# Order of two transfers in SyncE's queue: block inverse and growth factors

**Profile.** One profiled execution on the slowest core, in us unless ns is written; L12 is line 12 of the kernel. 1 busy time (PEld: TensorE's weight loads), 2 busy tenths in 40 slices (PEclk: granted clock), 3 DMA queues, 4 the chain that ended last, 5 costly groups with the idle time before them and its releaser, 6 DMA issues.

```text
span 2026.8 us, 39342 instructions
## 1 busy us (share of the span) xinstructions
PE 1956.5 (97%) x13642; PEld 1663.8 (82%) x13642; DVE 1318.2 (65%) x2953; ACT 915.3 (45%) x2571; POOL 851.1 (42%) x2221
## 2 busy tenths in 40 slices
PE   5789999999999999999999899999999999999999
PEld 3578888888888888888888788888888888887887
DVE  6777878787878787777876445555555444447442
ACT  4565656465655556555655522222323232324211
POOL 2466767676766676666767310001112011111111
PEclk8999999999999999999999999999999999999999
DMA  4133443544354534444433224333443534303441
GB/s 133 45 84 93 94 99 83 95 82 98 85 109 81 97 83 99 87 98 87 98 80 90 77 60 93 83 84 73 99 90 71 116 83 95 94 4 129 149 156 63
DMA packets 386870, 183.21 MB, mean 90 GB/s; under 512 B 249328, under 2 KB 367984, under 8 KB 384624
## 3 DMA queue, kind: packets, MB, share of 16 engines
q1 hardware_dynamic: 353488, 176.68, 36.9%
q10 hardware_dynamic: 33184, 4.01, 1.3%
HBM read 134.21 MB, written 46.40 MB: 89 GB/s over the span
## 4 chain that ended last, share of the span: by engine, by line
PE 63%; issue 12%; POOL 11%; DVE 6%; DMA 5%; ACT 1%; SPq 1%; ACTq 1%; POOLq 0%; DVEq 0%
PE bank L352 16%; PE bank L354 16%; PE bank L353 16%; POOL V L1808 4%; POOL prod L1806 4%; PE bank L588 2%; PE bank L599 2%; DMA VT<-v_dram 2%; PE bank L615 2%; PE bank L567 2%; PE bank L486 2%; PE bank L577 1%; POOL y_out L1862 1%; DMA A_in<-a_dram 1%; DMA decb<-dec_dram 1%
## 5 line engine op out<-in xcount | busy, mean ns | idle before, releaser
L1806 POOL TENSOR_TENSOR prod<-A_in,V 128x60 f32<-128x60 f32 (+24 forms) x992 | 301.9, 304 | 248.0 <-DMA A_in<-a_dram 177.6
L1808 POOL TENSOR_TENSOR V<-V,prod 128x60 f32<-128x60 f32 (+24 forms) x992 | 312.5, 315 | 77.7
L1138 ACT ACTIVATE hid<-bank,bias 128x512 f32<-128x512 f32 x128 | 88.3, 690 | 455.2 <-PE bank L354 453.4
L1852 POOL TENSOR_TENSOR ffn_w_lo<-ffn_raw,ffn_w_hi 128x1024 fp32r<-128x1024 f32 x32 | 77.9, 2437 | 468.8 <-ACT ffn_w_hi L1128 464.8
L1592 DVE TENSOR_TENSOR h_lo<-hid,h_hi 128x512 fp32r<-128x512 f32 x128 | 91.2, 713 | 265.7 <-ACT h_hi L1145 265.7
L1606 DVE SCALAR_TENSOR_TENSOR gate_acc<-bank,rw,gate_acc 128x512 f32<-128x512 f32 x240 | 177.5, 748 | 58.8 <-PE bank L354 58.8
L352 PE MATMUL bank<-ffn_w_hi,h_hi 128*128 128x512 f32 x512 | 199.3, 389 | 1.2 <-DVE h_lo L1592 1.0
L352 PE MATMUL bank<-xn_hi,ffn_w_hi 128*128 128x512 f32 x512 | 200.3, 391 | 0.0
L354 PE MATMUL bank<-xn_hi,ffn_w_lo 128*128 128x512 f32 x512 | 199.3, 389 | 0.0
L353 PE MATMUL bank<-xn_lo,ffn_w_hi 128*128 128x512 f32 x512 | 199.2, 389 | 0.0
L354 PE MATMUL bank<-ffn_w_hi,h_lo 128*128 128x512 f32 x512 | 199.2, 389 | 0.0
(11 more groups left out here) (226 smaller groups left out, 5058.5 us busy)
## 6 DMA issues: line engine op xcount, KB each, us to landing
E<-eg_dram SPq DMA_DIRECT2D x64, 256.0 KB, 6.4
A_in<-a_dram SPq DMA_DIRECT2D x32, 512.0 KB, 3.9
og_dram<-og SPq DMA_DIRECT2D x64, 256.0 KB, 2.2
ffn_raw<-w SPq DMA_DIRECT2D x32, 512.0 KB, 4.0
og_x<-og_dram SPq DMA_DIRECT2D x256, 64.0 KB, 2.6
ogT_dram<-og_y SPq DMA_DIRECT2D x64, 256.0 KB, 2.4
og_in<-ogT_dram SPq DMA_DIRECT2D x16, 1024.0 KB, 5.2
decb<-dec_dram SPq DMA_DIRECT2D x120, 128.0 KB, 4.1
```

The costliest lines, as they stand in the source:

```text
L1138: act.activation(hid[:, i % 2, :], bank[i % 4][:, :], ACT.Gelu_apprx_tanh, bias=bias1[:, k, f * NF + ft:f * NF + ft + 1]).then_inc(S_["gel ...
L1806: pool.tensor_tensor(prod[:, 0:m, 0:n], column, V[:, vb, 0:m, j:j + 1].to_broadcast([P, m, n]), MUL).then_inc(S_["product"], 1)
L1808: pool.tensor_tensor(V[:, vb, 0:m, j + 1:B32], V[:, vb, 0:m, j + 1:B32], prod[:, 0:m, 0:n], ADD).then_inc(S_["solve_step"], 1)
L1852: pool.tensor_tensor(fw[m, "lo", n % 2][:, :], raw[:, i % 2, :], fw[m, "hi", n % 2][:, :].bitcast(f32), SUB).then_inc(S_["ffn_lo"], 1)
```

**Old kernel.**

| what | value |
|---|---|
| median of 3 runs | 2023.52 us (2019.7 to 2023.94) |
| profiled execution | 2028.57 us, its span 2026.8 us |
| TensorE (PE) busy | 1956.5 us, 97% of the span |
| VectorE (DVE) busy | 1318.2 us, 65% |
| ScalarE (ACT) busy | 915.3 us, 45% |
| GpSimd (POOL) busy | 851.1 us, 42% |
| DMA | 183.21 MB, mean 90 GB/s |
| chain that ended last | PE 63%, issue 12%, POOL 11%, DVE 6%, DMA 5% |
| load of E, issue to landing | median 6.4 us |

**Task.**

```python
xn = _layernorm(x)
# attention: projections, causal convolution, then per token and head
def step(S, inp):
    qt, kt, vt, gt, bt = inp
    S = S * jnp.exp(gt)[..., None, None]
    v_adj = (vt - jnp.einsum('bhk,bhkv->bhv', kt, S)) * bt[..., None]
    S = S + kt[..., None] * v_adj[..., None, :]
    o = jnp.einsum('bhk,bhkv->bhv', qt, S)
    return (S, o)
# feed-forward: the two experts with the largest summed router score
h = jax.nn.gelu(jnp.einsum('nd,kdf->knf', x, w1s) + b1s[:, None, :])
y = jnp.einsum('knf,kfd->knd', h, w2s) + b2s[:, None, :]
out = jnp.einsum('nk,knd->nd', rw, y)
# result
x = x + s * _silu(out)
```

**Change tried.** SyncE issues the four loads of the block inverse before the two loads of the next block's growth factors; they stood between these two. The waits of each load, the sizes and all other engines are as before.

```diff
                 if now:
                     load_blocks(st)
+                if turned:
+                    load_inverse(st - 1)
                 if ahead:
                     load_growth(st + 1, 0)
-                if turned:
-                    load_inverse(st - 1)
-                if ahead:
                     load_growth(st + 1, 1)
```

More of the change, by code:

```diff
@@ L2005, in attention_step @@
                     load_blocks(st)
-                if ahead:
-                    load_growth(st + 1, 0)
                 if turned:
@@ L2010, in attention_step @@
                 if ahead:
+                    load_growth(st + 1, 0)
                     load_growth(st + 1, 1)
```

**Outcome.** The kernel now needs 1.6% more time.

| what | before | after |
|---|---|---|
| median | 2023.73 us (2019.7 to 2029.62, 4 runs) | 2056.87 us (2055.63 to 2057.96, 4 runs) |
| ratio, 95% interval | | 1.0162 [1.0145, 1.0179] |
| profiled execution, its span | 2028.57 us, 2026.8 us | 2056.04 us, 2053.9 us |
| TensorE busy | 1956.5 us | 1965.0 us |
| load of E, issue to landing, median | 6.4 us | 7.1 us |

The change makes the kernel slower by 33 us, 1.6%. The instructions and the bytes moved to and from HBM are the same, and so is TensorE's granted clock (0.99 over the span in both). The landing time of E in the table is a median over both halves; that of the first half alone, which is the one that moves behind VT, was 5.9 us before and 5.7 us after.

The account below looks back on a forecast made before the run. It took TensorE, nearly without a break in attention, to wait only on VectorE's fixed order. To the kernel before it added 15 us for E's lateness and nothing for VT: 2038 us, between 2021 and 2056 us.

Parts of the forecast that it names:

- VT gains no time of issue: SyncE's queue: VT's loads wait for the stored inverse anyway, so they can start at most 0.1 us sooner.
- E's first load goes out some 2.5 us later: SyncE's queue: the load of E's first half goes out after VT's loads, at about 1030.7, some 2.5 us later.
- the state update's idle time absorbs a part: VectorE: the scan ends 2.5 us later, 0.85 us idle absorbs a part, the update comes some 1.6 us late.
- the lateness is swallowed: VectorE, step looked at: transposes already waited 1.56 us for VT, so the update's lateness is just swallowed.
- bound of 34 us: TensorE: lateness of up to 1.6 us passed on in 21 blocks where E was waited for, at most 34 us.
- The term of 15 us: TensorE: somewhat less than half of 34 us, for its own projections in between and later loads perhaps landing faster.
- VT's earlier landing is worth about nothing: VectorE's transposes: nothing gained for the eight VT waits, 11.0 us in all.
- The rival that the loads behind VT's, of decay factors and weights, are what costs: SyncE's queue: rival from the follow-up experiments; these late loads cost the time, not E's wait; no chance given.

**Why the prediction was right in its direction and wrong in its size.**

The main cause of the measured 33 us: the first load of E is issued 2.8 us later in each step (4.70 against 1.92 us after the store, median), because SyncE now stands at the wait for the stored inverse and then issues four loads of some 0.45 us each before it. VectorE's scan waits for this landing (94.2 us in 30 waits, before 20.0 us in 21), the third state update of the step stands behind the scan in VectorE's order, and TensorE's keys of the fourth chunk wait for the update: 27.1 us in 27 waits that did not exist before. With that one load issued ahead of the store, and VT's loads still ahead of E's second half, the kernel took 2033.74 us against 2027.3 us before, a ratio of 1.0034 [1.0022, 1.0047] instead of 1.0162 [1.0145, 1.0179].

- That VT gains no time of issue, since its loads wait for the stored inverse anyway: right. They went out 2.86 us after the store's start, before 2.87 us. The Trainium skill, "DMA: Bandwidth & Descriptors", section "Anatomy of one DMA — SWDGE (gpsimd) path", says that semaphore waits take place on the issuing sequencer, ahead of the dispatch, and never in the DMA engines. The section describes transfers that GpSimd issues; here SyncE issues them, and the traces agree: SyncE's waits for this store at VT's loads grew from 8.6 us (24 waits) to 30.7 us (30 waits), and the load of E, which needs nothing of the store, went out behind them.
- That E's first load goes out some 2.5 us later: right (2.48 us in the step that the prediction looked at, 2.8 us by median). That its landing would not take longer was tacitly assumed, and it held by median (5.7 us from issue to landing, before 5.9 us; the rise from 6.4 to 7.1 us is that of both halves together). In the one step it took 0.8 us longer, and the scan began 3.3 us later, counted from the store (11.09 against 7.78 us).
- That the state update's idle time absorbs a part: right. Its wait for TensorE fell from 135.2 to 97.0 us, and an issue only 0.95 us later, with the wait alone put ahead of E, cost nothing measurable (ratio 1.0015 [0.9997, 1.0032]); at 1.80 us, with two of the four loads ahead, the kernel lost 1.00%, at 2.78 us, with all four ahead, 1.62%.
- That in the step looked at, where the transposes waited for VT, the lateness is swallowed: wrong. It looked at the transposes and the right-hand side behind them. TensorE needs the state update earlier than those, for the keys, and that had only some 0.5 us to spare (update done at 1036.53, keys started at 1037.04). In the changed kernel TensorE stood idle for 1.72 us in the same step. So such steps lose too, and 27 waits stand in the place of the 21 waits for E before: TensorE waits now also in 8 of the 9 steps (of the 29 with a third update) in which the scan of E's first half had not waited.
- The step that failed is the last one: from a bound of 34 us (21 times 1.6 us) it took "somewhat less than half", 15 us, because "TensorE has its own projections to run in between and later loads may land faster". Neither held. The keys stand in TensorE's queue ahead of the projection of v, which therefore waits with them; and the later load landed no faster to speak of (5.7 against 5.9 us). The term of 15 us measured 33 us. That its bound of 34 us was nearly the result is chance: the loss was not 21 times 1.6 us but 27 waits of 1.0 us each, with busy time of TensorE on top.
- That VT's earlier landing is worth about nothing: right, and for a stronger reason than was given. VT's landing fell from 4.5 to 2.4 us after issue and its eight waits of 11.0 us in all vanished, but the transposes began 1.2 us later, not sooner (12.25 against 11.01 us after the store), because the update ahead of them was late. And with E's first half early, putting VT's loads first or last behind it made 1.0034 against 1.0039.

The rival that the loads behind VT's, of decay factors and weights, are what costs: the kernel with only the wait put ahead of E issues the decay factors later than the changed one (7.00 against 6.72 us after the store) and is 2.4 us slower, within its interval. Only where the scan itself was moved to a later place did VectorE wait for decay factors, 16.3 us, and that move cost some 20 us without the change; why 13 us remained between the two kernels with the move is not settled, and these waits are only the likeliest part of it.

**What to carry to other kernels.**

In an in-order issue queue, a load that waits for nothing can fill the time in which the next one waits for a store; put behind the wait, it comes late by the wait and by all issues in between, and the waiting one gains nothing. When a landing gets later, follow it through the order of the engine that waits to the first thing that another engine takes from there, and look at what stands ahead of the independent work in that engine's queue: work behind the blocked instruction hides nothing. A delay is free up to the slack, and what goes beyond it counts in each step (here 2.78 us at the issue became 1.05 us at TensorE's keys), so multiply the rest by all steps that lose their slack, not by those that wait today.

**What the runs showed that was not expected.**

- A longer wait in a trace can be no loss, and a vanished one no gain. VectorE waited 38.6 us for E instead of 20.0 us with no measurable change, and with E's first half early it waited 1.5 us and the kernel was 6.4 us slower than before.
- Issuing the 256 KB of E's first half ahead of the store was not free: the store took 3.1 us to land by median instead of 1.9 us, SyncE waited 81.8 us for it at VT's loads (30.7 us in the changed kernel), and A_in took 0.7 us longer to land than before. Whether this is where the 6.4 us of that kernel come from was not tested.
- A median over loads that differ can mislead: E's landing rose from 6.4 to 7.1 us over both halves, while that of the first half, the one that was waited for, fell from 5.9 to 5.7 us.
- The matmuls behind TensorE's wait took longer. The pair of matmuls for the keys has 0.70 us in the trace after the wait and 0.60 us without one; over the whole kernel, with the projection of v, this makes 9 of the 27 us between the two spans. Ends of matmuls are modelled in this profile, so what share of that is real is not shown.
